# Moving the second half's projection-to-MLP-input chain to earlier MLP steps

### What is the reference?

```python
ada = silu(c) @ W_ada + b_ada
shift_msa, scale_msa, gate_msa, shift_mlp, scale_mlp, gate_mlp = split(ada, 6)
h = modulate(layernorm(x), shift_msa, scale_msa)
x = x + gate_msa * attention(h, W_qkv, b_qkv, W_proj, b_proj)
h = modulate(layernorm(x), shift_mlp, scale_mlp)
x = x + gate_mlp * (gelu(h @ W_fc1 + b_fc1) @ W_fc2 + b_fc2)
```

### Which lines change?

The second half's `add_second` moves from step 1 to step 0 in VectorE's order (ahead of the row maximum and oL of step 1), `normed` from the end of step 4 to the start of step 3, ahead of that step's row maximum; transposes, modulation and split move from steps 5, 6, 6 to steps 4, 5, 5. GpSimd adds the gated bias of both halves after its oL of steps 9 and 12; before, it added that of the first half in step 1 and that of the second after step 9. In the attention stage the transpose of a group's row maxima and its reading move from unit 2 to unit 3 of the first pass.

```diff
 # TensorE, attention
-                    if (p, u) == (0, 2):
+                    if (p, u) == (0, 3):
                         pe.wait_ge(mread, NG * b + 1)
                         pe.wait_ge(mxd, N1 * (NG * b + 2) + EARLY + 4)
                         max_rows(b, 1)
 # TensorE, MLP
                 if k == 1:
                     project(b, 1)
-                if k == 5:
+                if k == 4:
                     norm_chunks(b, 1)
 # ScalarE
-                    if (p, u) in ((0, 2), (1, 1), (2, 1)):
+                    if (p, u) in ((0, 3), (1, 1), (2, 1)):
                         max_first(b, p + 1)
...
-                if k == 6:
+                if k == 5:
                     front_mlp_ready(b, 1, more)
...
-                if k == 6:
+                if k == 5:
                     front_mlp(b, 1)
 # VectorE
             for k in range(STEPS):
                 units = MLP_AT[k] if more else []
+                if k == 3:
+                    normed(b, 1, x1, g_rs2, xn2, tiles_of(1), 2 * b + 2)
                 for h, n in units[0:2]:
                     maximum(b + 1, h, n)
...
+                if k == 0:
+                    add_second(b)
                 if k == 1:
-                    add_second(b)
                     aggregate_second(b, 1)
-                if k == 4:
-                    normed(b, 1, x1, g_rs2, xn2, tiles_of(1), 2 * b + 2)
-                if k == 6:
+                if k == 5:
                     split_mlp(b, 1, more)
 # GpSimd
         def add_bias(b, q):
             gp.wait_ge(xn2, TT * b + HT * (q + 1))
-            gp.wait_ge(h2r, 2 * b + q + 1)
-            gp.wait_ge(f1, STEPS * b + FM * q + 2)
+            gp.wait_ge(h2r, 2 * b + 2)
...
             low_mlp(b, 0)
-            add_bias(b, 0)
             inverse_std(1, ln2v, 2 * b + 2, g_rs2, tiles_of(1))
             low_mlp(b, 1)
...
-                if k == FM:
-                    add_bias(b, 1)
+                if k in (FM, FM + 3):
+                    add_bias(b, (k - FM) // 3)
```

### Where does the old version spend its time?

How to read it: one execution, slowest core, us unless ns; L and a number is a source line. 1 busy time by engine, 2 the same in 40 slices (tenths; PEclk the granted TensorE clock), 3 DMA queues, 4 the chain that set the end, 5 groups by cost and what they waited for, 6 DMA issues and landing times.

```text
span 495.1 us, 10081 instructions
## 1 busy us (share of the span) xinstructions
PE 431.3 (87%) x3365; PEld 309.6 (63%) x3365; DVE 336.4 (68%) x645; ACT 257.7 (52%) x424; POOL 135.2 (27%) x163
## 2 busy tenths in 40 slices
PE   1886478999997997999987997999998999998996
PEld 0455113557686884566687884566687884566996
DVE  3896687776677887765777877755687878435531
ACT  1121013886653336786653355786553346877453
POOL 1455001331410333232310334132310334101142
PEclk9997656999999899999999999999998999998998
DMA  8975640101455003101554003102553003000000
GB/s 240 252 227 165 146 111 9 51 4 33 135 149 118 0 26 100 50 3 33 148 149 103 1 26 99 50 2 64 153 140 77 0 26 98 2 3 2 1 25 24
DMA packets 35903, 37.69 MB, mean 76 GB/s; under 512 B 4602, under 2 KB 34001, under 8 KB 35861
## 3 DMA queue, kind: packets, MB, share of 16 engines
q1 hardware_dynamic: 35861, 37.08, 27.8%
HBM read 27.37 MB, written 9.45 MB: 74 GB/s over the span
## 4 chain that ended last, share of the span: by engine, by line
PE 51%; DVE 22%; issue 12%; ACT 4%; DMA 4%; SPq 4%; POOL 2%; DVEq 1%; ACTq 0%; POOLq 0%
PE Cb L480 9%; PE A L434 8%; PE B L464 8%; PE B L684 7%; DVE mx L1005 5%; PE A L368 5%; PE Db L661 2%; PE Cb L661 2%; DVE mx L1012 2%; DVE st L913 1%; DMA Pr<-in_w_ada 1%; DVE oL L1129 1%; DMA KS<-qk_scratch 1%; SPq L282 1%; DVE B L1073 1%
## 5 line engine op out<-in xcount | busy, mean ns | idle before, releaser
L1005 DVE TENSOR_REDUCE mx<-A 128x1 f32<-128x512 f32 x208 | 134.4, 687 | 37.1 <-PE A L434 36.9
L795 ACT ACTIVATE Pr<-B 128x1024 f32<-128x1024 f32 x128 | 126.5, 1018 | 61.7 <-PE B L464 60.9
L434 PE MATMUL A<-KS,QS 108*128 108x512 bf16 x208 | 81.7, 397 | 21.1 <-DVE mx L1005 13.4
L464 PE MATMUL B<-QS,KS 111*128 111x256 bf16 x512 | 77.1, 277 | 1.1 <-DMA QS<-mr 0.6
L480 PE MATMUL Cb<-Pr,V 128*32 128x256 f32 x1024 | 68.5, 385 | 0.0
L464 PEld LDWEIGHTS B<-QS,KS 111*128 111x128 bf16 x512 | 47.0, 99 | 28.5 <-issue 10.4
L684 PE MATMUL B<-W2H,oH 128*128 128x288 f32 x144 | 55.9, 388 | 0.2 <-POOL oL L1314 0.2
L434 PEld LDWEIGHTS A<-KS,QS 108*128 108x128 bf16 x208 | 20.3, 98 | 46.3 <-DVE mx L1005 26.3
L880 ACT ACTIVATE FQ<-Cb,biasC 128x256 f32<-128x256 f32 x36 | 17.1, 475 | 55.3 <-PE Cb L669 55.3
L684 PE MATMUL B<-W2H,oL 128*128 128x288 f32 x144 | 43.1, 299 | 0.0
L1270 POOL TENSOR_TENSOR qk<-FQ,qk 126x512 bf16<-126x512 f32 (+1 forms) x20 | 25.9, 1294 | 63.0 <-DVE qk L998 63.0
(11 more groups left out here) (205 smaller groups left out, 896.4 us busy)
## 6 DMA issues: line engine op xcount, KB each, us to landing
QS<-qk_scratch SPq DMA_DIRECT2D x96, 72.0 KB
KS<-qk_scratch SPq DMA_DIRECT2D x96, 72.0 KB
qk_scratch<-qk SPq DMA_DIRECT2D x16, 378.0 KB
xs<-in_x SPq DMA_DIRECT2D x4, 576.0 KB, 3.8
x<-in_x SPq DMA_DIRECT2D x4, 576.0 KB, 4.4
out<-x SPq DMA_DIRECT2D x8, 288.0 KB, 2.2
QS<-mr SPq DMA_DIRECT2D x96, 2.0 KB
Pr<-in_w_ada SPq DMA_DIRECT2D x6, 216.0 KB, 5.5
```

The source lines that it names most:

```text
L434: pe.matmul((A[n % 2] if bank is None else bank)[:, :], QS[0:QROWS, h, qb * P:(qb + 1) * P], KS[0:QROWS, h, :], start=True, stop=True).the ...
L464: i = pe.matmul(BB[u % 2][:, j // 2, half_of(j % 2)], KS[0:MROW + 3, g * G + j, kb * P:(kb + 1) * P], QS[0:MROW + 3, g * G + j, half_of(p ...
L795: act.activation(Pr[:, u % 4, :, :], BB[u % 2][:, :, :], ACT.Exp, scale=SCALE).then_inc(ex, 1)
L1005: dve.tensor_reduce(mx[:, g % 2, column(n):column(n) + 1], (A[n % 2] if bank is None else bank)[:, :], AX, ALU.max, negate=True).then_inc( ...
```

### How fast was the old version?

| | before |
|---|---|
| median of 3 runs | 501.98 us (498.52 to 503.39) |
| the profiled execution | 496.88 us, span 495.1 us |
| PE busy | 431.3 us, 87% |
| DVE busy | 336.4 us, 68% |
| ACT busy | 257.7 us, 52% |
| POOL busy | 135.2 us, 27% |
| PE busy in 140 to 167 us (MLP stage, first batch) | 23.72 of 27 us |
| PE busy in 350 to 375 us (third batch in the loop) | 23.25 of 25 us |
| PE busy in 457 to 476 us (last batch) | 18.24 of 19 us |

### What happened to the run time?

The kernel now needs 1.2% more time.

The changed kernel is slower: 503.35 us against 498.16 us (medians of 18 runs each, interleaved), ratio 1.0122 with a 95% interval of 1.0097 to 1.0146. Eighteen runs of the kernel before have a lower median than the three that were known ahead (501.98 us). Measured a second time, the ratio was 1.0107 (1.0056 to 1.0157).

A forecast was written before the change was run, and what follows sets the result against it. TensorE was taken to bound the MLP stage, where the change removes no work. Terms of +1.5 (MLP waits), -1.2 (bias addition) and -0.4 us (attention transpose) summed to near zero: 501.7 us, between 497.5 and 505.0.

The forecast's parts named there:

- moves about 0.4 us at most: First attention pass: the later row-maximum transpose shifts things at most this much; entered in the sum as -0.4 us.
- a wait of 0.8 us for the first row maximum: MLP step 3: TensorE's row-maximum matmul waits about 0.8 us for VectorE's reduction; an earlier 0.5 us wait goes away.
- one of about 1 us after the normalization: MLP step 4: TensorE waits about 1 us, as the row maximum it needs is put behind the normalized rows.
- the long one of 2.2 us: MLP steps: the wait following the split of the MLP input moves unchanged from step 6 to step 5.
- loss of 0.4 us a batch: MLP steps: the changed waits together cost about 0.4 us a batch, 1.5 us in four batches.
- GpSimd's bias addition: MLP stage: no longer overlapping VectorE's first subtraction saves 0.6 us a batch, 2.4 in four, perhaps half on the path.
- The strongest way to a gain: MLP steps: earlier split lets VectorE catch up, 2.2 us wait shrinks in three batches, 496 us; over 1% faster had 0.12.

### Why was the forecast wrong?

**The main cause: the row maxima reach the scores too late.** The change also moved the transpose of group 1's row maxima and its reading by ScalarE one unit later in the first attention pass. The forecast said of this move that it "moves about 0.4 us at most" in the whole run, and its sum took the 0.4 us as a gain. This is the step that failed: it gave no reason and did not follow the result to its reader. Behind the reading lie three GpSimd operations and six small transfers issued one after the other by SyncE, 4.1 us of issuing; where the scores of the second pass wait for them, those scores start 1.1 to 1.2 us after the last issue has ended, 7.1 to 7.2 us after the reading began. In the second batch of the kernel before they started 7.8 us after it, so there was about half a microsecond of room, and the reading came 1.5 us later.

The four first passes became 0.56, 1.01, 0.98 and 0.91 us longer, read where the clock was alike, 3.5 us together, of the 5.2 us that the medians moved. Three other kernels bear this out. With only the transpose and its reading moved the kernel took 499.46 us against 498.28 (ratio 1.0036, 1.0005 to 1.0067), at a granted clock of 0.949 against 0.944; at an equal clock, by an estimate from the runs' own times and clocks, that is 3.2 us. With the whole change but these six transfers issued from two engines, the waits at the second pass were gone and the time fell from 502.94 to 499.32 us, between half and 60% of the loss; the intervals of the two ratios, 1.0056 to 1.0157 and 1.0018 to 1.0082, still overlap, so the share is rough. Moving only the reading by two units, with all else as before, cost 15.1 us and put 11.3 us of waits there. The trace of before held all this: in the second batch the last of the six issues ended at 199.95 us, so the rows were there near 201.1, and the scores that need them started at 201.66.

**The MLP steps: the waits were right, their price was not shown.** The change makes TensorE's row-maximum matmuls wait for VectorE, which now does the second half's chain first. The forecast had a wait of 0.8 us for the first row maximum in a step, one of about 1 us after the normalization, and the long one of 2.2 us unchanged; measured were 0.77, 0.93 and 2.14 us. The forecast's loss of 0.4 us a batch was 0.6 us by the waits. It counted four batches, though the last makes no row maxima in its MLP steps and lost nothing there: 1.7 us in three, near the forecast's 1.5 by two errors that cancel. With the MLP part alone, however, the ratio was 1.0004 (0.9973 to 1.0035), and with the attention waits removed the rest of the change stood at 1.0050 (1.0018 to 1.0082). At an equal clock the two estimates are 0.9 and 2.0 us (standard error 0.4 each). The 1.7 us of the waits lie within about two standard errors of both and, with the 3.5 us of attention, make up the loss, but the times alone do not show them.

**GpSimd's bias addition: the credit was not on the path.** The forecast gave 1.2 us for taking it away from VectorE's first subtraction. That subtraction did shrink, from 1.05 to 0.43 us, but what follows it on VectorE now waits 0.72 us for the projection. Putting the two additions back, with the rest of the MLP part in, gave 1.0028 (0.9994 to 1.0061) against 1.0004: a gain of the size forecast can't be told from none by the times. A release time cannot be beaten by freeing the engine ahead of it.

**The clock.** In the profiled executions from 85 us to the last batch's MLP steps TensorE's granted clock fell three times before the change and four times after it. A fall costs about 1.7 us. With the difference in the start-up (the first scores came at 78.8 and 80.7 us) this accounts for 3.6 of the 8.6 us between the two single profiles and leaves 5.0, close to the 5.2 us between the medians. Whether the new waits make the falls more frequent was not isolated.

**The strongest way to a gain**, the 2.2 us wait shrinking after an earlier split, did not occur: it stayed 2.1 us and came one step earlier.

**The level.** The forecast took 501.98 us, a median of three runs, for the level of before; 18 runs put it at 498.16. The measured 503.35 us fell inside the stated range by luck: the level was 3.8 us too high, the change 5.2 us worse than before instead of 0.3 us better.

### What carries over to other kernels?

Before moving a small operation to a later slot, follow its result to its next reader across every engine and queue, and subtract: time of use minus time of arrival is the room, and a wait list that shows nothing does not show room. A chain of small transfers issued by one engine can be longer by its issues than by the last landing (here 4.1 us for six issues, and about 1.2 us from the end of the last one to the scores), and splitting the issues over two engines is a cheap way to shorten it. Before setting two kernels' medians against each other, compare their mean clocks too: here, by the estimate above, a difference of 0.005 hid more than a microsecond. When one change bundles moves in several stages, measure every stage's length from its own first instruction; here one 12.4 us stretch, the same to 0.01 us in every kernel that left it alone, pointed to the cause.

### What did the runs show of the hardware?

TensorE's granted clock falls to half, 1.2 instead of 2.4 GHz, in the middle of the work, after a wait. The windows of 1 us of the kernel before (stretch, length, busy PE, PEld, DVE, ACT, POOL, then the granted clock):

```profile
158.00:159.00 1.00, 0.45 (x4) 0.24 (x3) 0.96 (x4) 0.00 (x0) 0.46 (x1) 1.00 0.27 72
...
159.00:160.00 1.00, 0.00 (x0) 0.00 (x0) 1.00 (x3) 0.00 (x0) 0.27 (x1) 1.00 0.00 0
...
160.00:161.00 1.00, 0.40 (x3) 0.38 (x4) 1.00 (x2) 0.00 (x0) 0.00 (x0) 1.00 0.03 8
...
161.00:162.00 1.00, 1.00 (x7) 0.94 (x7) 1.00 (x4) 0.54 (x2) 0.00 (x0) 0.68 0.00 0
...
162.00:163.00 1.00, 1.00 (x6) 1.00 (x6) 1.00 (x3) 0.30 (x1) 0.00 (x0) 0.50 0.00 0
...
163.00:164.00 1.00, 1.00 (x7) 0.91 (x6) 0.00 (x1) 0.00 (x0) 0.00 (x0) 0.50 0.00 0
...
164.00:165.00 1.00, 1.00 (x6) 0.86 (x5) 0.53 (x1) 0.00 (x0) 0.00 (x0) 0.62 0.00 0
```

TensorE was idle for 2.2 us, worked again from 160.6 us at the full clock, and was put to half when it was already busy; the sum of what is missing in the four last windows is 1.7 us. The same wait in the next batch of the same execution cost no clock, and in the batch after that the clock fell again, so a wait of about 2 us may be paid once or nearly twice. The Trainium skill ("TensorE: Matmul & The Clock Gate", section "HAM oscillation — how this bites in real kernels") describes kernels whose waits for data make the following matmuls run at half rate; this trace agrees in kind, for a wait on VectorE (2.2 us idle, then 0.50 of the clock).

GpSimd issued three of the small transfers (2 KB each) in 1.65 us, 0.55 us each, and they landed 1.6 us after issue (median of 12). SyncE took 0.64 us for an issue (median of 96), and where the scores waited for its last transfer they started about 1.7 us after that issue began. So here the GpSimd issues were no worse.
